# Order of the products and the scores within a step of an attention loop on TensorE

### What is the reference?

```python
def _L0_xattn_ref(q, kv, Wq, Wk, Wv, Wo, rel_pos_bias, mask):
    ...
    scores = jnp.einsum('bhqd,bhkd->bhqk', Q, K) * scale
    rel = jnp.abs(jnp.arange(Mq)[:, None] - jnp.arange(Nk)[None, :])
    rel = jnp.clip(rel, 0, MAX_REL - 1)
    scores = scores + rel_pos_bias[:, rel][None]
    scores = jnp.where(m, scores, -1000000000.0)
    attn = jax.nn.softmax(scores, axis=-1)
    out = jnp.einsum('bhqk,bhkd->bhqd', attn, V)
    out = out.transpose(0, 2, 1, 3).reshape(Bq, Mq, H * D)
    return out @ Wo
...
x = x + _L0_xattn_ref(_layernorm(x), ctx_1024, ...)
h = ((_layernorm(x) @ weight) @ aux_weight1) @ aux_weight2
x = x + tanh(h + bias)
```

### What does the change do?

In a step, TensorE's list has the products first, then the scores of the step ahead, then the search piece. The other engines' lists are as they were.

```diff
             def slot(h, s, more):
                 groups = h // REP + 1
+                products(h, s, groups)
                 if s + LAG < STEPS or more:
                     scores(*ahead(h, s), groups if s + LAG < STEPS else (h + 1) // REP + 1)
-                products(h, s, groups)
                 for h2, u, j in searched(h, s, more):
                     seek(h2, u, j, h2 // REP + 1, more or j < ROW_STEP)
```

### What does the profiler show before the change?

One profiled execution on the slowest core, in us unless ns is written; L12 is line 12 of the kernel. 1 busy time (PEld: TensorE's weight loads), 2 busy tenths in 40 slices (PEclk: granted clock), 3 DMA queues, 4 the chain that ended last, 5 costly groups with the idle time before them and its releaser, 6 DMA issues.

```text
span 1845.4 us, 48233 instructions
## 1 busy us (share of the span) xinstructions
PE 1774.3 (96%) x18614; PEld 1133.6 (61%) x18614; DVE 1749.2 (95%) x2767; ACT 1627.0 (88%) x3225; POOL 475.6 (26%) x420
## 2 busy tenths in 40 slices
PE   4897999999999999999999999999999999999998
PEld 1353666666666666666666666666666666666667
DVE  7897999999999999999999999999999999999996
ACT  3777999999999999999999999999999999999964
POOL 4753212222222212232222212232222212132220
PEclk9999999999999999999999999999999999999999
DMA  8674000000113000000113000000113000000100
GB/s 276 202 225 159 7 7 23 6 28 7 38 37 96 7 7 26 3 29 6 41 34 95 8 27 8 2 29 6 41 40 90 8 27 7 7 24 6 36 2 13
DMA packets 49062, 80.35 MB, mean 44 GB/s; under 512 B 6432, under 2 KB 27936, under 8 KB 48832
## 3 DMA queue, kind: packets, MB, share of 16 engines
q1 hardware_dynamic: 48832, 77.26, 13.2%
HBM read 58.71 MB, written 18.53 MB: 42 GB/s over the span
## 4 chain that ended last, share of the span: by engine, by line
PE 67%; DVE 9%; issue 9%; ACT 6%; ACTq 0%; DVEq 0%
PE o_ps L1426 15%; PE s_ps L1407 14%; PE s_ps L1408 14%; PE a_ps L388 14%; PE o_ps L1428 8%; ACT prob L1457 3%; DVE s_ps L1497 2%; DVE words L464 2%; ACT words L423 2%; DVE prob_lo L1508 2%; DVE words L477 1%; PE s_ps L1208 1%; PE a_ps L397 0%; PE a_ps L1196 0%; DVE near_top L486 0%
## 5 line engine op out<-in xcount | busy, mean ns | idle before, releaser
L1457 ACT ACTIVATE prob<-s_ps 128x512 f32<-128x512 f32 x1632 | 984.5, 621 | 116.4 <-DVE s_ps L1497 105.3
L1508 DVE TENSOR_TENSOR prob_lo<-prob 128x1024 bf16<-128x1024 f32 (+1 forms) x816 | 866.7, 1065 | 31.5 <-ACT prob L1457 27.5
L423 ACT ACTIVATE words<-a_ps 128x512 bf16<-128x512 f32 x1392 | 843.4, 613 | 11.7 <-PE a_ps L388 9.7
L1426 PE MATMUL o_ps<-values,prob 128*128 128x129 f16 x6528 | 787.5, 221 | 5.1 <-DVE prob_lo L1508 3.9
L1428 PE MATMUL o_ps<-values,prob_lo 128*128 128x65 f16 x6528 | 744.2, 193 | 0.0
L1426 PEld LDWEIGHTS o_ps<-values,prob 128*128 128x128 bf16 x6528 | 604.7, 98 | 210.0 <-issue 9.6
L1428 PEld LDWEIGHTS o_ps<-values,prob_lo 128*128 128x128 bf16 x6528 | 588.1, 98 | 187.0
L1562 POOL TENSOR_TENSOR prob_lo<-prob 128x512 bf16<-128x512 f32 x272 | 338.7, 1245 | 1250.0 <-DVE prob_lo L1508 1250.0
L1407 PE MATMUL s_ps<-q_hihi,k_hilo 128*128 128x512 f16 x1632 | 618.1, 379 | 4.2 <-ACT prob L1457 4.2
L388 PE MATMUL a_ps<-k_seek,q_seek 128*128 128x512 f16 (+1 forms) x1664 | 609.6, 372 | 11.1 <-PEq L552 6.5
L1408 PE MATMUL s_ps<-q_low,k_high 128*128 128x512 f16 x1632 | 618.3, 379 | 0.0
(11 more groups left out here) (133 smaller groups left out, 596.7 us busy)
## 6 DMA issues: line engine op xcount, KB each, us to landing
words<-bias_scr SPq DMA_DIRECT2D x16, 896.0 KB, 4.7
v_scr<-vst SPq DMA_DIRECT2D x13, 516.0 KB, 4.8
values<-v_scr SPq DMA_DIRECT2D x24, 258.0 KB, 2.9
k_scr<-parts SPq DMA_DIRECT2D x12, 512.0 KB, 4.0
k_hilo<-k_scr SPq DMA_DIRECT2D x48, 128.0 KB, 3.0
q_scr<-parts SPq DMA_DIRECT2D x8, 512.0 KB, 4.1
q_hihi<-q_scr SPq DMA_DIRECT2D x64, 64.0 KB, 2.2
ctxT<-in_ctxT SPq DMA_DIRECT2D x13, 256.0 KB, 5.7
```

Source lines behind the costliest of these rows:

```text
L423: act.activation(to, seeking.a_ps[:, bank(u, i), 0:w], ACT.Copy).then_inc(seeking.s_copy, 1)
L1426: pe.matmul(acc, prob_hi[:, buf(h, s), rows, 1], values[:, t, :], start=(place == 0 and r % 2 == 0), stop=False, skip_group_check=True)
L1457: act.activation(prob[:, buf(h, s), :], s_ps[:, s % S_BUFS, :], ACT.Exp, scale=1.0 / SCALE).then_inc(s_exp, 1)
L1508: dve.tensor_tensor(prob_lo[:, bufs, :], prob[:, bufs, :], prob_hi[:, bufs, :, 1], ALU.subtract).then_inc(s_lo, 1)
```

### What were the times without the change?

| what | before |
|---|---|
| median of 3 executions | 1850.57 us (1847.53 to 1850.96) |
| profiled execution, its own time | 1847.3 us |
| its span in the trace | 1845.4 us |
| PE busy | 1774.3 us (96%) |
| DVE busy | 1749.2 us (95%) |
| ACT busy | 1627.0 us (88%) |
| POOL busy | 475.6 us (26%) |
| mean granted TensorE clock | 0.996 |

### What was predicted before the run?

The prediction took TensorE to bound the loop and added about 3 us, a quarter of 13.8 us, to 1850.6 us, making 1853.6 us. It forecast 1853.5 us, range 1844 to 1866 us.

### Did it help?

The kernel now needs 1.3% more time.

| what | before | after |
|---|---|---|
| median | 1849.68 us (1847.53 to 1850.96, 4 executions) | 1873.59 us (1871.49 to 1877.42, 4 executions) |
| ratio to before | | 1.0134, 95% interval 1.0121 to 1.0146 |
| span of the profiled execution | 1845.4 us | 1872.0 us |
| PE, DVE, ACT busy | 1774.3, 1749.2, 1627.0 us | 1782.1, 1749.7, 1628.2 us |

The change costs 23.9 us, 1.3%.

What follows compares the result with a forecast made beforehand.

Steps and rivals of the forecast that it cites:

- TensorE bounds the loop, and only its standstill can move the time: Whole loop: TensorE's matmuls are busy 99.16 of 100 us and unchanged in number, leaving about 1% standstill to move the time.
- What shrinks is the time between a step's scores and its products, by the 0.43 us of the scores, and the distance from the search piece to the scores stays: Each step: ScalarE and VectorE get less time between scores and products; two scores matmuls take about 0.43 us; search-to-scores distance stays.
- The low part comes at the same moment, and TensorE stands still for 0.58 us instead of 0.15: Products waiting for VectorE's late low part: no scores run ahead of them, costing 0.43 us at each such place.
- The start of a half waits for the copy of the sums with the same two pieces, a search and a scores, ahead of it as before: Start of each half: a search and a scores still precede the wait for the sums; no separate cost was given.
- A quarter of 13.8 us, since later waits shrink by as much: 32 halves, one late low part each at 0.43 us, sum to 13.8 us; about 3 us taken, as later waits shrink.
- ScalarE's copy of the sums is released sooner and half of its 8.8 us of waits goes away: Handover of sums: copy released 0.43 us sooner relative to scores, giving about 1846 us; faster by over 0.2% had chance 0.15.

### Why was the prediction wrong?

**The main cause of the measured outcome.** Some 15 to 20 of the 23.9 us are lost at the two turns of a head, where the products of a new half may not begin before ScalarE has copied the old sums out of `o_ps`. With products first, a step's products end sooner after the scores that TensorE did a few steps before, but ScalarE still has all its work on those scores to do, and the copy of the sums stands behind that work in its list. So the copy comes late, and TensorE waits for it: the copy began 0.44 us behind the last products at step 51, where it had been 0.04 us, and 0.84 us at step 0, where it had been 0.11 us. The Trainium skill says of the queues of ScalarE, VectorE and GpSimd, on the page "PSUM — Partial Sum Buffer", section "Engine vs sequencer instructions", that they are strict FIFO. This trace agrees: at step 51 the copy of the sums began 0.48 us behind a search copy that stands ahead of it, although its products had ended 0.45 us before.

With ScalarE's copy alone put one place sooner in its list, and TensorE's new order kept, the kernel took 1853.99 us instead of 1873.59. With TensorE's old order put back in the six steps around the turns it took 1856.75 us. With the new order in those six steps alone, and the old one in all others, it took 1865.86 us, where the kernel before took 1850.93 us beside it. In the trace TensorE stands still 17.5 us more at the 31 turns of the changed kernel than before.

At step 51 ScalarE has two exponentials and two search copies between the scores that it waited for and the copy of the sums. It needed 2.00 us for them, and the last products ended 1.55 us after those scores, where it had been 2.34 us. At step 0 a chain through VectorE takes the place of that work. ScalarE's timeline of the changed kernel there, then VectorE's and TensorE's:

```profile
907.65 0.60 ACT L1457 ACTIVATE prob<-s_ps 128x512 f32<-128x512 f32 x1 [0.37 <-DVE s_ps L1497]
908.14 0.60 ACT L1463 ACTIVATE o_sb<-o_ps 128x516 f32<-128x516 f32 x1
...
904.86 1.23 DVE L1508 TENSOR_TENSOR prob_lo<-prob 128x1024 bf16<-128x1024 f32 x1
...
906.86 0.76 DVE L1497 SCALAR_TENSOR_TENSOR s_ps<-words,keep,s_ps 128x512 f32<-128x512 f32 x1 [0.17 <-PE s_ps L1408]
908.13 0.69 DVE L1508 TENSOR_TENSOR prob_lo<-prob 128x512 bf16<-128x512 f32 x1
...
906.36 0.38 PE L1408 MATMUL s_ps<-q_low,k_high 128*128 128x512 f16 x1
...
907.11 0.19 PE L1428 MATMUL o_ps<-values,prob_lo 128*128 128x65 f16 x1
...
908.84 0.22 PE L1426 MATMUL o_ps<-values,prob 128*128 128x129 f16 x1 [0.89 <-DVE prob_lo L1508]
```

The same pieces in the kernel before:

```profile
895.63 0.60 ACT L1457 ACTIVATE prob<-s_ps 128x512 f32<-128x512 f32 x1
896.13 0.59 ACT L1463 ACTIVATE o_sb<-o_ps 128x516 f32<-128x516 f32 x1
...
894.85 0.75 DVE L1497 SCALAR_TENSOR_TENSOR s_ps<-words,keep,s_ps 128x512 f32<-128x512 f32 x1
...
894.29 0.38 PE L1408 MATMUL s_ps<-q_low,k_high 128*128 128x512 f16 x1
...
895.83 0.19 PE L1428 MATMUL o_ps<-values,prob_lo 128*128 128x65 f16 x1
```

After, the scores of a band tile end at 906.74, VectorE's bias on them at 907.62, the exponential follows at 907.65, and only then comes the copy of the sums, 1.40 us behind the scores and 0.84 us behind the last products, which ended at 907.30. Before, the scores ended at 894.67 and the copy began 1.46 us behind them, but the last products ended only at 896.02, so that the copy was 0.11 us behind these. The difference, 0.73 us, is the 0.74 us that the mean over the heads shows. What has changed is the time from the scores to the last products: 1.35 us before and 0.56 us after, 0.79 us less. At step 51 it is the same 0.79 us. It is the 0.43 us of a pair of scores plus the 0.35 us of a step's products, since the scores come later in a step and the products sooner.

**TensorE bounds the loop, and only its standstill can move the time.** Right. A head took 1.50 us longer, 16 of them make 24.0 us, and that is the loss.

**What shrinks is the time between a step's scores and its products, by the 0.43 us of the scores, and the distance from the search piece to the scores stays.** The first half is the right quantity at about half its size: 0.79 us by the trace, as above. The second half is wrong. From a search piece to the scores behind it went 0.22 us before (944.87 to 945.09) and 0.56 us after (956.68 to 957.24), because the products now stand between the two.

**The low part comes at the same moment, and TensorE stands still for 0.58 us instead of 0.15.** This step failed by a misreading. The 0.15 us wait that the prediction took from the timeline, at 999.92 us in the kernel before, lay at step 0 of a head, and the record names VectorE's low part as what ended it. Counted off in VectorE's list, the low part of that step and the copy of the sums ahead of it are these:

```profile
996.21 1.22 DVE L1508 TENSOR_TENSOR prob_lo<-prob 128x1024 bf16<-128x1024 f32 x1
...
999.23 0.59 ACT L1463 ACTIVATE o_sb<-o_ps 128x516 f32<-128x516 f32 x1
```

The low part had ended at 997.43, and the copy of the sums ended at 999.82, 0.10 us ahead of the products. In the changed kernel's lines for step 0 the same label stands on a wait of 0.89 us. There the low part that ends at 908.82 belongs to a later step; that of step 0 had ended at 906.09, and the copy of the sums ended at 908.74. When ScalarE's copy was moved and nothing of VectorE's list, the standstill there fell from 1.06 to 0.26 us. So the label was a neighbour in time, and the wait was for the sums. The low part that really comes late is that of step 42. Its wait of 0.50 us is not what must be cured: with the old order put back in steps 34 to 42 it fell to 0.07 us, the wait for the row maximum behind it grew from 0.54 to 0.97 us, and the kernel still took 1873.68 us.

**The start of a half waits for the copy of the sums with the same two pieces, a search and a scores, ahead of it as before.** This is the step that cost most, as it put the turns at nothing. The two pieces on TensorE's side are indeed the same, but the prediction looked at TensorE's list only. It did not ask when ScalarE would be free to begin the copy. Before the change ScalarE had 0.18 us of idle time ahead of the copy at step 51 and none at step 0, and the last products moved 0.79 us closer to the scores that it works on.

**A quarter of 13.8 us, since later waits shrink by as much.** Half right. The repayment is real in the middle of a half, where the row maximum's wait fell from 0.82 to 0.54 us as step 42's products began to wait 0.50 us. It isn't there at the turns: with the turns alone changed, the row maximum's wait stays at 0.82 us and the full 1.15 us a head is lost. An event in each of 32 halves had been put at 0.43 us, and 13.8 us in all. It was 0.41 us at step 51 and 0.74 us at step 0, 17.5 us over the 31 turns. That the whole bound was nearer to the outcome than its quarter is luck, as it had been worked out for late low parts and not for the copy of the sums. So 1853.5 us came out where 1873.59 us was measured.

**ScalarE's copy of the sums is released sooner and half of its 8.8 us of waits goes away.** This was the way to a faster kernel, and it is wrong for this list of ScalarE: those waits rose to 15.1 us on the weight loads and 7.3 us on PE.

**What stays open.** About 3 to 6 us remain when the turns are mended in either way: 1856.75 and 1853.99 us against 1850.93 us. The trace places them in the middle of a half, where the waits ahead of step 34's search piece (0.13 us), step 42's products and the row maximum together are 0.34 us a head longer than before. The traces also show a likely reason. Ahead of that place VectorE last waits for scores at step 32: its bias begins 0.04 us behind the end of those scores, in the kernel before and in the changed one. Step 42's low part ends 15.16 us behind the same scores in both. So VectorE's work hangs on the scores, and the scores come later in a step by the 0.35 us of the products. That would cost 0.35 us a head, an estimate from these numbers that is near the 0.34 us. No run tried it by itself; the run with the old order in steps 34 to 42 leaves the place of step 32's scores as in the changed kernel, and there too the low part ends 15.16 us behind them.

### What carries over to other kernels?

When two neighbouring pieces of a loop's step trade places, the distance from the one in an earlier step to the other in a later step changes by the length of both, here 0.43 and 0.35 us, and not of one. Where one engine hands a buffer over to another, a new order in the first engine's list has to be judged by both lists: ask when the second engine is free to serve, by what its own list puts in front, and not only how much work the first has left to cover the wait. A wait that sits at the one place of a loop where a buffer is handed over is worth looking at separately from the hundred steps that are alike, since six steps of 102 carried most of this result. A label that names what ended a wait should be held against the other releases in the same 0.1 us, and against which step the named instruction belongs to, before a sum is built on it.

### What did the runs show of the hardware?

ScalarE's instructions overlap in the record: the exponentials and search copies of 0.60 us each begin 0.48 to 0.50 us apart. The copy that began at 960.84 in the changed kernel did so 0.48 us behind the start of the search copy at 960.36, which ran until 960.95. So an instruction in front in the list costs the one behind it about 0.5 us, not its recorded 0.6 us. A product group that TensorE begins after the copy of the sums starts 0.05 us after the end of that copy at step 51 (961.45 to 961.50) and 0.10 us at step 0 (908.74 to 908.84).
